# Deformable sampling in seven blocks: a second sample buffer, and another order of the preparing work

## The diff under test

There are two `samp` buffers, used by turns, so that a block's first write waits for the store of two blocks ago. The token stage's weights and inputs are loaded during blocks 1 and 2 instead of right after the first x rows. Of the 18 taps that block 1 needs, 10 instead of all are computed before the first unit's loop, and the others at two per unit. The next block's positions are made at groups 4 to 8 instead of 1 to 5. In the preparing part, six PSUM banks instead of two are used; the first three table pieces are written by ScalarE straight from PSUM instead of copied by VectorE; the first tables and positions come before rows 3 and 4; and ScalarE makes block 0's mask exponential, y hats and x distances between the last tables.

```diff
-        samp = sb("samp", [LT, NLT, C])
+        samp = sb("samp", [LT, 2, NLT, C])
...
-        TAPS_PER_GROUP = 2
+        TAPS_PER_GROUP, FIRST_TAPS, EARLY_TAPS = 2, 8, 10
...
-            return {3 + k: ("pos", k) for k in range(4)} | {18 + l: ("tok", l) for l in range(tiles(t + 1))}
+            return {9 + k: ("pos", k) for k in range(4)} | {18 + l: ("tok", l) for l in range(tiles(t + 1))}
...
-        early_order = [*(("rows", a) for a in range(5)), *(("pos", k) for k in range(4)), ("rows", 5), ("rows", 6),
-                       ("table", 0), ("table", 1), *(("tok", l) for l in range(tiles(0))), *(("table", a) for a in range(2, BPI))]
+        early_order = [*(("rows", a) for a in range(3)), *(("table", a) for a in range(3)), *(("pos", k) for k in range(4)),
+                       ("rows", 3), ("rows", 4), *(("tok", l) for l in range(tiles(0))), ("rows", 5), ("rows", 6),
+                       *(("table", a) for a in range(3, BPI))]
+        EARLY_BANKS = 6
...
             def store_samples(t):
 
-                sp.wait_ge(s_add, t * G + (G + 1))
+                sp.wait_ge(s_add, (t + 1) * G)
                 m = tile_tokens(t)
                 sp.dma_start(samp_dram[block_start(t):block_start(t + 1)].rearrange("(l p) c -> p l c", p=m),
-                             samp[0:m, 0:tiles(t)]).then_inc(s_store, 16)
+                             samp[0:m, t % 2, 0:tiles(t)]).then_inc(s_store, 16)
...
-                if g == 8 and t + 1 < NBLK:
+                if g == 9 and t + 1 < NBLK:
                     store_px(t + 1)
-                if g == 2 and t >= 1:
+                if t == 1 and g % 2 == 1 and g // 2 < len(tokens_in.weights):
+                    load_weight(g // 2)
+                if t == 2 and g % 2 == 1 and g // 2 < NTB:
+                    load_x(g // 2)
+                if g == 3 and t >= 1:
                     store_samples(t - 1)
-                if g == 4 and t >= 2:
+                if g == 6 and t >= 2:
...
+            def first_z_rows(a):
+
+                src = bank(None, "rows", a)[0:C, 0:PIECE].rearrange("c (h y x) -> c h y x", h=2, x=W)
+                if a == 0:
+                    nc.scalar.activation(z[0:C, HALF, 0, :], src[:, 1, 0], ACT.Identity, scale=vec[:, 0:1], bias=vec[:, 1:2])
+                for h in range(2):
+                    i = nc.scalar.activation(z[0:C, a * PR:(a + 1) * PR, h, :], src[:, h], ACT.Identity,
+                                             scale=vec[:, 0:1], bias=vec[:, 1:2])
                 i.then_inc(s_free, 1)
...
-            mask_exp(0)
-            for k in range(3):
-                dx_abs(0, k)
+                if (kind, k) == ("rows", BPI - 1):
+                    mask_exp(0)
+                elif (kind, k) == ("table", 3):
+                    dy_abs(0)
+                    dy_hat(0)
+                elif (kind, k) == ("table", 4):
+                    dx_abs(0, 0)
+                elif (kind, k) == ("table", 5):
+                    dx_abs(0, 1)
+            dx_abs(0, 2)
             last_third(0)
-            dy_abs(0)
-            dy_hat(0)
...
-            def collect(g, tf, stored):
-
+            def collect(u, tf):
+
+                t, g = divmod(u, G)
                 pool.wait_ge(s_tf, tf)
-                if stored is not None:
-                    pool.wait_ge(s_store, stored)
-                Q.tensor_tensor(samp[:, :, g * CG:(g + 1) * CG], acc[:, g % 2], zeros[:], ALU.add).then_inc(s_add, 1)
+                if u == 0:
+                    pool.wait_ge(s_store, 16)
+                elif g == 0 and t >= 2:
+                    pool.wait_ge(s_store, 16 * t)
+                Q.tensor_tensor(samp[:, t % 2, :, g * CG:(g + 1) * CG], acc[:, g % 2], zeros[:], ALU.add).then_inc(s_add, 1)
...
-            EARLY_TAPS = 10
-            for i in range(EARLY_TAPS):
+            for i in range(FIRST_TAPS):
                 add_tap(i)
             for u, part in ((0, 0), (0, 1), (1, 0), (1, 1)):
                 distances(u, None, part)
+            for i in range(FIRST_TAPS, EARLY_TAPS):
+                add_tap(i)
             for part in range(2):
                 weights(0, part)
-            for i in range(EARLY_TAPS, taps_until(1)):
-                add_tap(i)
...
-                    first = taps_until(1) + u * TAPS_PER_GROUP
+                    first = EARLY_TAPS + u * TAPS_PER_GROUP
```

More of the change, by code:

```diff
@@ L258, in conv_stage @@
         s_z = sem("z_ready")
+        s_pad = sem("first_rows_padded")
         s_tap = sem("tap_added")
@@ L298, in conv_stage @@
         pool_taps = [(half, k) for t in range(1, NBLK) for half in convs(t) for k in range(P)]
-        TAPS_PER_GROUP = 2
+        TAPS_PER_GROUP, FIRST_TAPS, EARLY_TAPS = 2, 8, 10
         def taps_until(t):
             return sum(P * len(convs(n)) for n in range(1, t + 1))
-        assert all(taps_until(t + 1) <= taps_until(1) + TAPS_PER_GROUP * (t * G + 1) for t in range(1, NBLK - 1))
+        assert all(taps_until(t + 1) <= EARLY_TAPS + TAPS_PER_GROUP * (t * G + 5) for t in range(NBLK - 1))
         def at_half(t):
@@ L333, in bank @@
         def bank(t, *item):
+            if t is None:
+                i, k = divmod(use(t, *item) % EARLY_BANKS, 3)
+                return t_ps[:, i, 4 * k:4 * (k + 1)].rearrange("q s y -> q (s y)")
             return ring[:, use(t, *item) % 2]
@@ L384, in _, with load_weight, load_x @@
                     spread(u, k)
-            for dst, name in tokens_in.weights:
+            def load_weight(i):
+                dst, name = tokens_in.weights[i]
                 sp.dma_start(flat(dst[:]), d[name]).then_inc(tokens_in.consts_loaded, 16)
-            for b in range(NTB):
+            def load_x(b):
                 m, first = rows_of(b), first_column(b)
@@ L432, in fill @@
             def fill(n):
-                wait(pe, s_free, n - 1)
+                wait(pe, s_free, n - EARLY_BANKS + 1 if n < len(early_order) else n - 1)
             def rows(a):
@@ L448, in table @@
             def table(a):
-                pe.wait_ge(s_z, a + 1)
+                if a < 3:
+                    pe.wait_ge(s_free, use(None, "rows", a) + 1)
+                else:
+                    pe.wait_ge(s_z, a - 2)
                 fill(use(None, "table", a))
@@ L499, in _ @@
             pe.wait_ge(s_const, CONSTS)
-            pe.wait_ge(s_zero, 5)
+            pe.wait_ge(s_zero, 6)
             for kind, k in early_order:
@@ L509, in _ @@
                     tokens(0, None, k)
+            pe.wait_ge(s_free, len(early_order))
             for t in range(NBLK):
@@ L539, in pad_rows @@
                     i = nc.scalar.activation(xpad[0:C, row:row + PR, 1:W + 1], src[:, h], ACT.Identity,
+                                             scale=vec[:, 0:1], bias=vec[:, 1:2])
+                i.then_inc(s_pad if a < 3 else s_free, 1)
+            def first_z_rows(a):
[4 more added lines that the diff above has]
+                    i = nc.scalar.activation(z[0:C, a * PR:(a + 1) * PR, h, :], src[:, h], ACT.Identity,
                                              scale=vec[:, 0:1], bias=vec[:, 1:2])
@@ L603, in _ @@
             act.wait_ge(s_const, CONSTS)
-            act.wait_ge(s_zero, 5)
+            act.wait_ge(s_zero, 6)
             for kind, k in early_order:
-                if (kind, k) == ("rows", 3):
-                    sqrt(1)
-                if kind == "rows":
+                if kind == "rows" and k < 3:
+                    pad_rows(k)
+                    if k == 2:
+                        sqrt(1)
+                        for a in range(3):
+                            first_z_rows(a)
+                elif kind == "rows":
                     pad_rows(k)
@@ L681, in first_taps @@
             def first_taps():
-                dve.wait_ge(s_free, use(None, "rows", 2) + 1)
+                dve.wait_ge(s_pad, 3)
                 rows = len(convs(0)) * PR
@@ L701, in z_rows @@
                     k = V.tensor_copy(z[0:C, a * PR:(a + 1) * PR, h, :], xpad[0:C, row:row + PR, 1:W + 1])
-                if a == 0:
-                    for h in range(2):
-                        k = V.tensor_copy(z[0:C, HALF, h, :], xpad[0:C, 1 + (h + 1) * HALF, 1:W + 1])
                 k.then_inc(s_z, 1)
@@ L710, in positions @@
                 if part == 0:
+                    dve.wait_ge(s_free, use(t, "pos", 1) + 1)
+                    V.tensor_scalar(px_raw[:], px_raw[:], -1.0, float(W), ALU.max, ALU.min).then_inc(s_pc, 1)
                     dve.wait_ge(s_free, use(t, "pos", 3) + 1)
                     V.tensor_scalar(lower_half[:], py_raw[:], float(HALF), None, ALU.is_ge).then_inc(s_pc, 1)
-                    V.tensor_scalar(px_raw[:], px_raw[:], -1.0, float(W), ALU.max, ALU.min).then_inc(s_pc, 1)
                 elif part == 1:
@@ L717, in positions @@
                 else:
-                    dve.wait_ge(s_pc, s + 1)
+                    dve.wait_ge(s_pc, s + 2)
```

(25 more changed lines are left out.)

## The program it belongs to

```python
x: (8, 56, 56, 64); G = 16 groups of Cg = 4 channels; P = 9 sampling points
xn  = layer_norm(x, ln1_g, ln1_b)
xp  = xn @ inp_w.T + inp_b                       # the image that is sampled
x1  = depthwise_conv_3x3(xn, dw_w) + dw_b        # 9 taps per pixel and channel
off = (x1 @ off_w.T + off_b).reshape(N, H, W, G, P, 2)
m   = softmax((x1 @ mask_w.T + mask_b).reshape(N, H, W, G, P), axis=-1)
# per pixel, group and point: bilinear sample of xp at (own place + grid + off), zeros outside
out = (bilinear(xp, places + off) * m).sum(over P)   # (N, H, W, C)
y   = x + out @ out_w.T + out_b                  # the token stage starts here
```

## The kernel as it stood

| what | value |
|---|---|
| median of 3 runs | 1453.62 us (1452.62 to 1454.98) |
| profiled execution, its own time | 1452.67 us |
| span of its slowest core, which the rows show | 1450.9 us |
| spans of the 8 cores | 1437.4 to 1450.9 us |
| TensorE busy | 1257.7 us (87%) |
| VectorE busy | 1146.7 us (79%) |
| ScalarE busy | 1046.1 us (72%) |
| GpSimd busy | 707.3 us (49%) |
| first to last sampling matmuls | from 53.97 us on; the last block's store starts at 1055.7 us |

### Its profile

How to read it: one execution, slowest core, us unless ns; L and a number is a source line. 1 busy time by engine, 2 the same in 40 slices (tenths; PEclk the granted TensorE clock), 3 DMA queues, 4 the chain that set the end, 5 groups by cost and what they waited for, 6 DMA issues and landing times. The chain is left out here.

```text
span 1450.9 us, 26127 instructions; the slowest of 8 cores (1437.4 to 1450.9 us)
## 1 busy us (share of the span) xinstructions
PE 1257.7 (87%) x9236; PEld 1021.9 (70%) x9236; DVE 1146.7 (79%) x4107; ACT 1046.1 (72%) x1087; POOL 707.3 (49%) x871
## 2 busy tenths in 40 slices
PE   4688988998889888999799989989949799977998
PEld 2678977998789878998789879979947333323433
DVE  7469988899699969998799959979946478775653
ACT  2678978798688868896889768979823577763543
POOL 3679967777577534543454435445425233310000
PEclk9979999999899999999899979989976699996998
DMA  1958886788668767988688648979610000000000
GB/s 30 209 145 218 225 218 172 223 222 219 169 187 240 211 188 194 238 224 215 170 225 224 192 140 231 236 183 250 167 36 1 1 1 1 1 1 0 8 5 12
DMA packets 63594, 211.53 MB, mean 146 GB/s; under 512 B 23625, under 2 KB 25539, under 8 KB 63459
## 3 DMA queue, kind: packets, MB, share of 16 engines
q1 hardware_dynamic: 63464, 209.87, 54.3%
HBM read 206.43 MB, written 3.41 MB: 145 GB/s over the span
## 5 line engine op out<-in xcount | busy, mean ns | idle before, releaser
L494 PE MATMUL t_ps<-tab,hx 112*124 112x116 f32 (+1 forms) x7200 | 869.4, 282 | 112.7 <-DVE acc L801 98.2
L494 PEld LDWEIGHTS t_ps<-tab,hx 112*124 112x124 f32 (+1 forms) x7200 | 839.4, 195 | 153.6 <-DVE acc L801 133.9
L801 DVE CUSTOM_DVE_ANT_0 t_ps<-t_ps,hy 124x261 f32<-124x261 f32 (+1 forms) x1600 | 636.8, 459 | 79.9 <-PE t_ps L494 79.6
L592 ACT ACTIVATE ab<-ab,hat_bias 112x1488 f32<-112x1488 f32 (+1 forms) x336 | 460.5, 1405 | 43.9 <-DMA ab<-px_dram 42.7
L842 POOL TENSOR_TENSOR dy<-iota_y,py 128x522 f32<-128x522 f32 x224 | 220.9, 986 | 315.7 <-DVE hx L758 315.7
L758 DVE TENSOR_SCALAR hx<-ab 112x1488 f32<-112x1488 f32 (+1 forms) x224 | 210.2, 939 | 56.9 <-POOL hy L863 56.9
L801 DVE DVE_READ_ACCUMULATOR2_ANT acc<- 124x1 f32 (+1 forms) x1600 | 222.3, 139 | 0.0
L863 POOL TENSOR_TENSOR hy<-dy,mask 128x522 f32<-128x522 f32 x224 | 212.8, 971 | 11.2 <-issue 9.2
L600 ACT ACTIVATE hx<-ab 112x1488 f32<-112x1488 f32 (+1 forms) x112 | 147.0, 1312 | 18.0 <-PE t_ps L494 17.8
L582 ACT ACTIVATE dy<-dy 128x1044 f32<-128x1044 f32 (+1 forms) x112 | 108.7, 971 | 55.0 <-POOL dy L842 54.7
L1354 ACT ACTIVATE e<-s_ps 128x1024 f32<-128x1024 f32 x98 | 95.0, 1021 | 42.4 <-PE s_ps L1110 42.4
(11 more groups left out here) (159 smaller groups left out, 941.1 us busy)
## 6 DMA issues: line engine op xcount, KB each, us to landing
ab<-px_dram SPq DMA_DIRECT2D x192, 651.0 KB, 6.8
ab<-px_dram SPq DMA_DIRECT2D x144, 504.0 KB, 5.9
px_dram<-px_raw SPq DMA_DIRECT2D x4, 279.0 KB
x_in<-in_x_dram SPq DMA_DIRECT2D x6, 128.0 KB, 5.5
s_in<-samp_dram SPq DMA_DIRECT2D x6, 128.0 KB, 6.2
out_dram<-o_sb SPq DMA_DIRECT2D x6, 128.0 KB, 2.0
px_dram<-px_raw SPq DMA_DIRECT2D x3, 216.0 KB
w<-in_w_dram SPq DMA_DIRECT2D x1, 512.0 KB
```

The costliest lines, as they stand in the source:

```text
L494: i = nc.tensor.matmul(t_ps[0:m, n % 2, p, 0:YC], hx[:, g % 2, first:first + m], tab[:, g * YC:(g + 1) * YC], start=True, stop=True)
L592: nc.scalar.activation(v, v, ACT.Abs, bias=hat_bias[:, 0:1]).then_inc(s_ab, 1)
L801: i = V.tensor_tensor_reduce(out=tv, in0=tv, in1=hy[0:m, g % 2, l], scale=1.0, scalar=0.0, op0=ALU.mult, op1=ALU.add, accum_out=acc[0:m, g ...
```

## A guess before measuring

Sampling was taken as bound by TensorE, VectorE and ScalarE in lockstep near full load, with removable time where this stops. Boundaries 52 + start 18 + smaller stalls about 6 = 76 us less, giving 1377 us, range 1352 to 1400.

## Timing with the edit

Change in run time: -5.2%.

| | before | changed |
|---|---|---|
| median of 4 runs | 1453.17 us | 1377.64 us (1373.97 to 1382.87) |
| span of the slowest core in the profile | 1450.9 us | 1376.1 us |
| median span of the 8 cores | 1442.3 us | 1368.9 us |

The ratio is 0.9481, with a 95% interval of 0.9449 to 0.9513: 75.5 us or 5.2% are gone. The last store of samples starts at 979.4 us instead of 1055.7 us, which is 76.3 us earlier, so the gain arises in the sampling stage. The token stage behind it takes as long as before (396.7 us to the end of the span, 395.2 us before).

What follows compares the result with a forecast made beforehand.

Steps and rivals of the forecast that it cites:

- The boundaries: Six block boundaries in sampling: two samp buffers remove GpSimd's wait for the old block's store, 6 x 8.7 = 52 us.
- The further 6 us "from smaller stalls that the boundaries leave behind": Sampling stage: about 6 us more gained from smaller stalls that the block boundaries leave behind.
- The start: Start of the kernel: earlier first and second y weights, with some clock regained, give 18 us in all.
- earlier first y weights: Start: ScalarE makes the y hat between the tables instead of after all of them, 6 us.
- moving eight taps out of the way of the second ones: Start: the eight taps before the second y weights are spread over four groups, about 10 us.
- a little of clock: Start: some of TensorE's clock regained, within the 18 us in all; no size of its own given.
- The token loads: Token stage's loads, moved amid sampling: they cost at most a few us.
- The way to a slower end: Sampling without pauses: x-row loads cannot catch up, every group waits for rows, about 1460 us; chance of slower 0.02.

## Looking back

### Why the prediction came out at the right time

The prediction was 1377 us, and the kernel took 1377.64 us. The main cause of the gain is the second samp buffer. Put alone into the kernel before, it took off 58.4 of the 75.5 us (1393.6 us against 1452.0 us). The changed kernel with one buffer kept only a lead of 14.4 us at the last unit, all of it from block 0; the lead is how much earlier than in the kernel before GpSimd's copy of the same unit into samp starts, as the median of the cores.

**The boundaries: mechanism right, size too small.** The prediction said that GpSimd stands at each of six block boundaries until the old block's store has landed, that VectorE and TensorE stand behind it, and that two buffers remove this; it reckoned 6 x 8.7 = 52 us. With the buffer alone they gave 59.6 us, 8.7 to 12.8 us each. At the second boundary the old block's last copy ended at 355.24 us, but its store, 124 KB, stands behind three loads of x rows in the issuing engine's list and was issued only at 366.06 us. Timeline of the kernel before there, GpSimd's last copy of the old block, then the issuing engine, then GpSimd's first copy of the new one:

```profile
355.01 0.23 POOL L852 TENSOR_TENSOR samp<-acc,zeros 128x16 f32<-128x16 f32 x1
```

```profile
362.89 3.13 SPq L379 DMA_DIRECT2D ab<-px_dram  x3
366.06 0.36 SPq L405 DMA_DIRECT2D samp_dram<-samp  x1
```

```profile
374.35 0.22 POOL L852 TENSOR_TENSOR samp<-acc,zeros 128x16 f32<-128x16 f32 x1 [10.31 <-DMA samp_dram<-samp]
```

The copy could go on only 8 us after the store's issue. No run issued the store earlier and kept one buffer, so what that would have given is not known. The term was too small because the loss was counted over one boundary of one core: with the buffer alone the fifth boundary gave 12.8 us and the other five 46.8 us, 9.4 each. TensorE's clock falls in each pause, and how long it stays down differs. At the fifth boundary, in the windows of the slowest core of the kernel before, TensorE is busy all 10.00 us of the last window and issues only 44 matmuls, at a clock of 0.50 (window, length, busy us of PE, PEld, DVE, ACT and POOL with the number of instructions, granted clock, DMA share, GB/s):

```profile
830.00:840.00 10.00, 9.19 (x75) 8.37 (x74) 5.41 (x26) 3.56 (x4) 1.09 (x1) 1.00 0.82 209
840.00:850.00 10.00, 5.11 (x20) 4.57 (x21) 5.39 (x23) 6.58 (x7) 5.91 (x9) 0.55 0.49 139
850.00:860.00 10.00, 10.00 (x44) 9.15 (x43) 4.34 (x17) 8.66 (x10) 3.50 (x5) 0.50 0.46 140
```

Core 0 of the same execution is back at full clock one window after its pause:

```profile
830.00:840.00 10.00, 3.01 (x16) 2.83 (x15) 4.51 (x18) 6.58 (x7) 5.70 (x9) 0.77 0.32 98
840.00:850.00 10.00, 10.00 (x60) 8.98 (x59) 5.68 (x25) 7.13 (x9) 2.91 (x5) 0.72 0.54 130
850.00:860.00 10.00, 8.93 (x79) 8.65 (x77) 9.47 (x41) 8.88 (x10) 5.23 (x7) 1.00 0.77 203
```

GpSimd's wait was shorter on the slowest core (8.9 us, 10.2 us on core 0), and yet from group 8 of the fifth block to group 8 of the sixth it took 138.1 us, core 0 135.3 us, and with the second buffer 124.1 to 124.2 us on every core. By the clock records of all eight cores, TensorE's clock is down for 10.0 to 20.5 us at this boundary and for 3.5 to 10.5 us at the others. The two cores with 10.0 us took 134.6 and 135.3 us from group 8 to group 8, the three with 17.0 us or more 136.5 to 138.5 us. So a longer time at the low clock goes with some 3 us more at this boundary, which GpSimd's waits (8.7 to 10.2 us) do not explain; no run changed the clock alone. Why it stayed down longer here, where the groups go from four tiles to three, was not tried.

**The further 6 us "from smaller stalls that the boundaries leave behind": not a separate term.** This step failed, and the prediction gave no row for it. From group 8 of a block to its end the lead of the changed kernel stays level within 0.6 us. With the buffer alone all boundaries gave 59.6 us instead of 52; that the added 6 us nearly fill this gap is luck.

**The start: near in sum, wrong in its parts.** The prediction gave 18 us: 6 from earlier first y weights, about 10 from moving eight taps out of the way of the second ones, and a little of clock. Measured were 15.4 us in block 0 (median of the cores). The taps give 7.4 us and not 10: moved alone on top of the buffer they brought the second y weights forward by 9.3 us, but the third then waited 2.36 us for ScalarE, which had stood 6.0 us for x rows. With the eight taps put back into the changed kernel 8.0 us were left: these belong to the preparing order and the moved token loads together, and the loads account for about 2 of them. The first y weights did come 5.5 us earlier, but VectorE's first sum only 3.4 us: the new order made ScalarE wait 5.05 us for GpSimd's taps and distances ahead of its tables, so TensorE waited 7.32 us for the last table, and the x distances came late. Part of the gain at the y weights turned into a wait at the x hats.

The clock has a part in the start, as the prediction said, though no run shows how large. Windows of the kernel before:

```profile
60.00:80.00 20.00, 10.86 (x78) 10.32 (x77) 11.58 (x43) 13.02 (x13) 18.66 (x29) 0.83 0.74 186
80.00:100.00 20.00, 20.00 (x102) 16.85 (x101) 10.86 (x44) 11.77 (x14) 10.64 (x18) 0.66 0.54 146
```

In the second window TensorE is busy all the time, at a clock of 0.66, and issues 102 matmuls; the changed kernel issues 160 and 151 in the same two windows, both at 1.00. The second y weights start 12.6 us earlier (59.47 against 72.07 us), so 2.8 of the 15.4 us arise behind them. That they come from the clock fits these rows but was not tried apart.

**The token loads: the cost was not there.** "At most a few us" of cost was foreseen for moving them into blocks 1 and 2. With the loads put back behind the first x rows the changed kernel took 1377.64 us, as it did without that, and the lead in block 0 fell from 15.4 to 13.1 us: moving them gained about 2 us there.

**The way to a slower end did not happen.** It was that the pauses let the loads of x rows catch up, so that without them every group would wait for its rows. ScalarE's waits for them did grow over the sampling stage, from 42.7 to 66.7 us; first the kernel before (30 to 1060 us), then the changed one (30 to 985 us):

```profile
ACT ab L592 <- DMA ab<-px_dram: 42.7, 64, 1.9
```

```profile
ACT ab L618 <- DMA ab<-px_dram: 66.7, 79, 2.8
```

But TensorE kept its rate with the loads at 223 and 224 GB/s (windows of the changed kernel):

```profile
500.00:600.00 100.00, 93.45 (x804) 88.76 (x803) 91.83 (x376) 88.41 (x79) 51.57 (x55) 1.00 0.96 223
600.00:700.00 100.00, 93.66 (x803) 88.94 (x802) 92.44 (x382) 87.56 (x71) 50.50 (x56) 1.00 0.98 224
```

That is 804 and 803 matmuls in 100 us; the kernel before had 807 in a stretch without a pause, also with the loads at 224 GB/s:

```profile
560.00:660.00 100.00, 92.54 (x807) 89.28 (x808) 93.04 (x382) 89.86 (x77) 51.17 (x55) 1.00 0.85 224
```

The x rows are fetched two units ahead, and ScalarE, 88% busy, had slack to wait in.

So the main way in which the time was gained was foreseen, but that the time itself came out this close is luck: a boundary term too small by some 7 us and a remainder of 6 us that had no row made up for each other, while the start was 2.6 us too large.

### What to carry to other kernels

Look at what an off-path engine does at the seams of a loop: GpSimd was busy half the time, and six waits of about 10 us in it, for a small store, cost 4% of the kernel, because everything else stood behind the one product that it makes per group. A second buffer of 256 floats per partition moved that wait a whole block back, and no reordering of the work around it was needed. When a change pulls an early step forward, look at which engine now waits in order for it: here some 2 of the first 5.5 us became a wait of ScalarE and then of TensorE.

### What the runs showed of the hardware

A stop of TensorE cost more than its own length. At the fifth boundary of the kernel before it stood 5.70 us on the slowest core and 6.99 us on core 0 (start us, length us, engine, work):

```profile
844.89 4.19 PE L494 MATMUL t_ps<-tab,hx 112*128 112x116 f32 x18 [5.70 <-DVE acc L801]
```

```profile
837.33 4.19 PE L494 MATMUL t_ps<-tab,hx 112*128 112x116 f32 x18 [6.99 <-DVE acc L801]
```

The boundary cost 14.0 and 11.2 us there (138.1 and 135.3 us from group 8 to group 8, against 124.1 us with the second buffer). GpSimd's waits of 8.9 and 10.2 us, which had set off these stops, went with some 20 and 10 us of reduced clock, so the price is not read from the length of the wait either. On the slowest core the granted clock was 0.55 and 0.50 in the two windows of 10 us after GpSimd's wait, and at the second boundary 0.64 and 0.85; in the changed kernel the second boundary shows 1.00. TensorE was busy for all 10.00 us of the window at 0.50, so its busy time alone does not show the loss. A clock of 0.50 is the lower of its two levels, 1.2 of 2.4 GHz. The Trainium skill, in "TensorE: Matmul & The Clock Gate", section "HAM oscillation — how this bites in real kernels", describes TensorE's clock falling when it waits for DMAs between bursts of work; the rows here agree (0.50 after the stop of 5.70 us), with the DMA two engines away from TensorE.
